# Attention and a routed feed-forward net on one core: three score banks for the row maxima, two for all other products

## What was changed

Three PSUM banks hold scores for the maxima in place of two, and the 32 blocks of 128x512 of a pair are taken in groups of two and one alternately (21 groups in place of 16 steps). Group n waits for the reduction of group n - 2 in place of the one before. A block's bank is its number modulo 3; the other products get two banks in place of three. The step orders of all engines are other ones; TensorE's string has 40 more `M`. The product of the experts' second bias stands at the end of its group in place of its start. SyncE writes the first routing choice out and fetches the masks before it waits for the weights.

```diff
-XB, MAXB, PVB, FB, NFB = 0, 2, 4, 5, 3
+XB, MAXB, PVB, FB, NFB = 0, 2, 5, 6, 2
...
+BLOCKS = 2 * KEYS
+GROUPS = [(k, min(k + (1 if k % 3 == 2 else 2), BLOCKS)) for k in range(BLOCKS) if k % 3 != 1]
+
+
+def bank_free(U, n):
+
+    if n >= 2:
+        return U, n - 2
+    if U == 0:
+        return None
+    return U - 1, len(GROUPS) - (1 if n == 0 else 2)
...
-            keep(0)
-            sp.wait_ge(choice_kept[0], 16)
-            masks(0)
             sp.wait_ge(*pool0.at("b2_bf"))
-            routes(0)
...
+            keep_choice(0)
+            masks(0)
+            routes(0)
+            keep_weight(0)
             weights(0)
...
-                    for n in range(KEYS):
-                        t, half = n // 2, n % 2
+                    for n, blocks in enumerate(GROUPS):
...
-                        if U or n:
-                            pe.wait_ge(*vec0.at("max", *before(U, n)))
-                        for i in range(2):
+                        if bank_free(U, n):
+                            pe.wait_ge(*vec0.at("max", *bank_free(U, n)))
+                        for k in range(*blocks):
+                            t, half, i = k // 4, k // 2 % 2, k % 2
                             r = slice(64 * pr + 32 * i, 64 * pr + 32 * i + 32)
-                            last = mm(psum[:, MAXB + i, :], q_all[r, u, t * P:(t + 1) * P],
+                            last = mm(psum[:, MAXB + k % 3, :], q_all[r, u, t * P:(t + 1) * P],
                                       k_all[r, u, half * 512:(half + 1) * 512], start=True, stop=True)
...
-                            if kind == "beta" and j == 1:
-                                pe.wait_ge(part_loaded, 96)
-                                pe.wait_ge(route_loaded[c // 2], 96)
-                                pe.wait_ge(*pool0.at("w_lo", 4))
-                            mm(psum[:, n, :], b2_part[:, j - 1, o:o + P], route[:, tokens],
-                               start=True, stop=False)
...
                                 if m == MC - 1:
-                                    last.then_inc(*pe0.one(kind, c, it, j))
+                                    if kind == "beta" and j == 1:
+                                        pe.wait_ge(part_loaded, 96)
+                                        pe.wait_ge(route_loaded[c // 2], 96)
+                                    mm(psum[:, n, :], b2_part[:, j - 1, o:o + P], route[:, tokens],
+                                       start=False, stop=True).then_inc(*pe0.one(kind, c, it, j))
...
-                        V.tensor_reduce(half_max[:, pr, n // 2, :, n % 2], psum[:, MAXB:MAXB + 2, :], AXX,
-                                        ALU.max).then_inc(*vec0.one("max", U, n))
+                        bank = MAXB + k % 3
+                        V.tensor_reduce(block_max[:, pr, k:end], psum[:, bank:bank + end - k, :], AXX, ALU.max
+                                        ).then_inc(*vec0.one("max", U, n))
```

More of the change, by code:

```diff
@@ L69 @@
     "pe": (
[L70 to L79, removed]
@@ L80 @@
-        "FFFXXFFFFFFFFFFFFFFXXFFFFXFFXFFFXXFFFFFXXFFFFXFFFFFXXFFFFFXXFFFFFXXFFFFFXXXGGXGGGXXXXGGGGG"
-        "GXGGGGGXGGGGGGGGXXGGXGGGGGGGGGGGGXXGGGGXGGGGXGXXGGGGGXGXGGGXGXGGGGGXXGGGGXXGGGGGXGGGGGXXFF"
-        "FXXXFFFXXGXXXGXGGGGOGGGOOOGGGOO"
+        "SKKKKKKKKKMKSSMMSSGGGGGFMMFFMMSFMMTFSMKKMKMMMKKKMMKKKKMFFFFFFFMFFFMMFFFFFMFFFFFFFFMMMFFFGG"
+        "FFMMXFFFFFFMTFFFFFFXMMTTFFFFFFFFFMXXTMXFFFXXXGMXGGGGXXXGGGGMXXGGGMXGXGGGMXMGXGGGGGGGMXMXGG"
+        "GGGGMGGGMXGGXGGMXMXGGGXMGGGXGGXMXMMXGGGGGXXXXFMXMFFFFFMMXXMXGGMXXXMFFFFMMFFMFFFFFFGMMXGXGM"
@@ new lines @@
+        "MXGXMXXFFFMXFXMXMFFFFGGGGGGMGGGGGGMMMGGGGMXGGGGXXFFFFFFFFFFFFMMXFFXGGMMFFFFFFFFFMMXFFFMMFF"
+        "XMXXMMFFFFFFFXMFFFXMXFXXFFFXMXMFFFFFXMFFFFFMXFFXFFXMXFFFFFXMMFFXXMFFFXXMXFFFTXMXFFMXXFFFFF"
+        "XFFXMXXTGMXXGGGGXXGGGMXXGGGMXGGGGGGGGGGGGGGGXMGGXMMXXGGGGXMXMGGGGGGXMGGGGMXGXGGGMXMXGGGGGM"
+        "XGGGXMXMGGGGGGXXMXMMXGGGGXXMXGGMXXGGGMXGGGGGXXXGGMXFMXXFFFFXFMXXMXXFFMMXXFFFOGGGMXMOGGMMXG"
+        "MXOGMXMXGGGXGOMMFFFFFFFFMFFFFFFXMMFFXFFFFMXXFMXXGGFFMFFFMMXXFFFFFFFFFFXFFFXMMXXFFFFXXFFFMX"
@@ L83 @@
+        "FFFXMXFFFXXXOGMXXGGGMXXGGGXXXGGGMXGGGGMXGGXGMXMGGGGGGGXMMXXGGGGGGGGGGGGGMXMXGGGGMXXGGGGGGG"
+        "MXXGGMXMFXMMXXFFFFFMMXXGXMMFFFXXXFGGGGGMMXXFFFMXFFFXXFFFFFFMMGGGGGGGGMXXXXMFMGFFGMMXFMMXGG"
+        "XGGGGGGGGFFMMFFFFFFFFFXXFFFXFFFFFFFFFFFFXGGFFFXXFFFFFFXFFFFFXFXFFFFXXFFFFXFXXFFFFFXFFFFFXX"
+        "FFFXFFXFFFFXXFXFFFFXFFFFXXXXGXXGGGGGGXGGGGGXGGGGGGGGGGGGGGGGXXXGGGGGXGGGXGGGXGGGGGXXXGGGGG"
+        "GXGGGGGGXXXGGGGGXXGGGGGGXGGXGGGXGGGGXXFXXXFFFFXFXXXGXXGGGGGOGGOGGGOOGOO"
     ),
     "act": (
-        "SSSSTKKKKKKSSGGGGGFFFFSSSTKSSFKSKKKKKKFFFGFXTFTXSXXXXXFXXXGGXXGXGXXXGXFFFXXFFXGGFXFFGXGGXX"
@@ L86 @@
-        "FFGXGGXGGXFGFXXFXFXXXFFXXTFTXXXFXXXXXTXFXXXXGGXGGXXXXGXGXXGXXXXGXFFFXFXFXFFFFFOGGGXGXGXGGG"
-        "GGXFFXXXFGXXFXFXXXXXFXXXXXGGXGXGXXXGFFFXFXFXGFGGXGGXXFFFXGGFXGGGXXFXXFGFXFXXXFXFXXFXXXFXXF"
-        "XXGGXGXGXXXGGXXXGXGXFFFXFXFXGGGGGGOGGGG"
+        "SSSTSKKKKKKSSGGGGGFFFSSSFTFSSKSKKKSKKKKFFFGFXTFTXXXFXXXXXXGGXXGXGXXXGXFFFXFXFXGGXFFFGXGXGX"
+        "XFFGGGXGGXFFGXXFFXXXFFXXXXFXXFXXTTXXFXXXXTXGGGXGXXXGXXXGXXGXXXXGXFFFXFXFXFFFFFOGGGXGXGXGGG"
+        "GGXFFXXXGFXXFXFXXXFXXXXXXXGGXGXXGXGXFFFXFXFXGFGGXGXGXFFFXGGXXFGGGFXXXFFGFXFXXFXXXXFXXXFXFX"
@@ L89 @@
+        "XXGGGXGXXGXXXGXGXXGXFFFXFXFXGGGGGGOGGGG"
     ),
     "vec": (
[L91 to L95, removed]
+        "SSSTSTTFTSSKKKKKKMSSGMSSMSSSSSSSSSSMMMMSSSSMSMMMMMMKKKKMFFMFMMFMMMMMMMMMFFMMMFFTMFTMGGGGFM"
@@ L96 @@
+        "MMFFMMTFMMMMGMMTMMGMMMGGMMGGGXXGGMMFFMTFMMMTTTTTTTMMFMMMMMMFGGMMMMFMMMFMMMMMMMMMMMMMMMMXXM"
+        "FMMMMGMTTMMMFTTTTMGGGMGMFFFFMMMMMFXMMXMMFMMMMMMFFMMMMMFGGMGGGGGGGMGMMGMFFFXXFMMFMMOMMMOOFO"
+        "FMMOMMMMMMMMFMGMMFGMMFFFMGMGGGMMGOFXXMMFMMFMMFGMMGMMGGMMMMMGGGGGMMFFFMMMGMGGFMMMFFXMMMMMXM"
+        "FMMMMGGGGFFFXXFFFFGGFFFFGGGGGGGGGGGGXXFFOOGGOOOGGOO"
     ),
     "pool": (
-        "SSSSTFFFFFFFSFFFGSGGGGGGGGGFFSGFGGFFGFFFFFFFGGGFGGFGGGGGFGGFFFFFFFFFFFGGGGGGGGGGFFFGGGGFFF"
-        "FFFFFFGFGGGFGGGGGGFGGF"
+        "SSSSTFFFFFFFFFSSFGGGGGGGGGGFFFFGSGGGFFFFFFFFFFGGGGGGGGGGFFGGFFFFFFFFFFGGGGGGGGGGFFGGGFFFGF"
@@ L100 @@
+        "FFFFGGGFFFFGGGGGGGFGGF"
     ),
@@ L242, in program @@
         q_less = sb("q_less", [P, S], F16)
-        half_max = sb("half_max", [P, 2, TB, 2, 2], F32)
+        block_max = sb("block_max", [P, 2, BLOCKS], F32)
         less = sb("less", [P, TB, P], F16)
@@ L334, in weights, with keep_choice @@
                     [P, 2, CH])).then_inc(weight_loaded[lane], 16)
-            def keep(b):
+            def keep_choice(b):
                 sp.wait_ge(*act0.at("choice", b))
@@ L339, in keep, with keep_weight @@
                              ).then_inc(choice_kept[b], 16)
+                sp.wait_ge(choice_kept[b], 16)
+            def keep_weight(b):
                 sp.wait_ge(*act0.at("weight", b))
@@ L342, in keep @@
                              ).then_inc(weight_kept[b], 16)
+                sp.wait_ge(weight_kept[b], 16)
             def routes(b):
@@ L359, in _ @@
                     sp.dma_start(b2_part[at:at + E, s, :], b2_bf[:, p, :]).then_inc(part_loaded, 16)
-            sp.wait_ge(weight_kept[0], 16)
+            keep_choice(0)
+            masks(0)
+            routes(0)
+            keep_weight(0)
             weights(0)
@@ L363, in _ @@
             weights(1)
-            keep(1)
-            sp.wait_ge(choice_kept[1], 16)
+            keep_choice(1)
             routes(1)
-            sp.wait_ge(weight_kept[1], 16)
+            keep_weight(1)
             for c in (2, 3):
@@ L588, in experts @@
                                 continue
-                            if kind == "beta" and j == 1:
-                                pe.wait_ge(part_loaded, 96)
-                                pe.wait_ge(route_loaded[c // 2], 96)
-                                pe.wait_ge(*pool0.at("w_lo", 4))
-                            mm(psum[:, n, :], b2_part[:, j - 1, o:o + P], route[:, tokens],
-                               start=True, stop=False)
                             for m in range(MC):
                                 if kind == "beta" and j == 1:
+                                    if m == 0:
+                                        pe.wait_ge(*pool0.at("w_lo", 4))
                                     pe.wait_ge(*vec0.at("masked", c, it, m))
@@ L599, in experts @@
                                 hi, lo = (hid[:, m, part, j - 1, :] for part in range(2))
-                                mm(psum[:, n, :], w_hi[:, a:a + P], hi, start=False, stop=False)
+                                mm(psum[:, n, :], w_hi[:, a:a + P], hi, start=m == 0, stop=False)
                                 yield
@@ L603, in experts @@
                                 yield
-                                last = mm(psum[:, n, :], w_lo[:, a:a + P], hi, start=False,
-                                          stop=m == MC - 1)
```

(11 more changed lines are left out.)

## The computation

```python
def ref(x, ...):                                   # x: (2, 1024, 128) f16
    xn = _layernorm(x)
    q, k, v = split(xn @ w_qkv + b_qkv)            # 8 heads of 16
    attn = softmax(q @ k.T / 4) @ v
    att = attn @ w_proj + b_proj
    logits = gelu(xn @ w_r1 + b_r1) @ w_r2 + b_r2
    top_p, top_i = top_k(softmax(logits), 2)       # the shares are made to sum to 1
    cur, vel = xn, 0
    for _ in range(2):
        ctx = concatenate([cur, vel])
        shared = inl(gelu(ctx @ w_s1 + b_s1) @ w_s2 + b_s2, cur, vel, mu)
        routed = sum over the two experts e of top_p *
                 inl(gelu(ctx @ w1[e] + b1[e]) @ w2[e] + b2[e], cur, vel, mu)
        x_next, vel = sw * shared + (1 - sw) * routed
        halt = sigmoid(gelu(x_next @ w_h1 + b_h1) @ w_h2 + b_h2)
        refined = gelu(x_next @ w_f1 + b_f1) @ w_f2 + b_f2
        cur = cur + halt * refined * integration_weight
    return x + att + cur
```

## Baseline

| | |
|---|---|
| three executions | 399.63, 401.98, 403.19 us |
| the profiled execution | 399.87 us, span 397.9 us |
| TensorE busy (matmuls, 2548) | 356.0 us, 89% |
| TensorE weight loads | 150.1 us, 38% |
| VectorE busy | 305.1 us, 77% |
| ScalarE busy | 311.9 us, 78% |
| GpSimd busy | 127.3 us, 32% |
| granted clock of TensorE | 0.98 of full speed; 0.50 between 40 and 50 us |
| TensorE busy from 0 to 50 us, then 50 to 100 us | 26.8 us, 47.3 us |
| VectorE busy from 250 to 300 us, then 300 to 350 us | 45.3 us, 19.6 us |

### Its profile

One profiled execution on the slowest core, in us unless ns is written; L12 is line 12 of the kernel. 1 busy time (PEld: TensorE's weight loads), 2 busy tenths in 40 slices (PEclk: granted clock), 3 DMA queues, 4 the chain that ended last, 5 costly groups with the idle time before them and its releaser, 6 DMA issues.

```text
span 397.9 us, 6630 instructions
## 1 busy us (share of the span) xinstructions
PE 356.0 (89%) x2548; PEld 150.1 (38%) x2548; DVE 305.1 (77%) x412; ACT 311.9 (78%) x370; POOL 127.3 (32%) x124
## 2 busy tenths in 40 slices
PE   0498499899999999999999999999999979999985
PEld 0242023434333433443443433344434334443443
DVE  4648897899998868899999997899986730091934
ACT  1557565777899998667679998868898988778893
POOL 2354586104024860002300777202312862005000
PEclk9999589999999999999999999999999999999999
DMA  7000433000000000003231000000000000000001
GB/s 287 5 1 3 110 119 105 2 2 1 2 1 2 0 2 1 5 11 109 71 89 54 2 27 2 2 0 28 2 0 1 2 0 2 2 0 2 0 2 54
DMA packets 8399, 10.97 MB, mean 28 GB/s; under 512 B 1529, under 2 KB 5969, under 8 KB 8369
## 3 DMA queue, kind: packets, MB, share of 16 engines
q1 hardware_dynamic: 7920, 10.18, 8.0%
q10 hardware_dynamic: 448, 0.38, 0.3%
HBM read 9.39 MB, written 1.13 MB: 26 GB/s over the span
## 4 chain that ended last, share of the span: by engine, by line
PE 42%; ACT 12%; DVE 5%; issue 4%; ACTq 0%; DVEq 0%
PE psum L499 6%; PE psum L602 6%; PE psum L604 6%; PE psum L600 6%; ACT L680 5%; ACT probs L763 4%; PE psum L514 4%; PE psum L484 3%; PE psum L615 2%; DVE half_max L1034 2%; DVE hid L1092 2%; PE psum L569 2%; PE psum L593 1%; PE psum L627 1%; ACT g L782 1%
## 5 line engine op out<-in xcount | busy, mean ns | idle before, releaser
L1034 DVE TENSOR_REDUCE half_max<-psum 128x2 f32<-128x1024 f32 x128 | 156.1, 1219 | 30.1 <-PE psum L484 27.4
L763 ACT ACTIVATE probs<-psum 128x1024 f16<-128x1024 f32 x128 | 131.1, 1024 | 44.9 <-PE psum L499 39.3
L680 ACT ACT_TABLE_LOAD x61 | 78.3, 1283 | 3.8 <-issue 2.7
L600 PE MATMUL psum<-hid,w_hi 128*128 128x512 f16 x160 | 60.9, 380 | 1.8 <-DVE hid L1092 1.7
L602 PE MATMUL psum<-hid,w_hi 128*128 128x512 f16 x160 | 60.8, 380 | 0.0
L604 PE MATMUL psum<-hid,w_lo 128*128 128x512 f16 x160 | 60.7, 380 | 0.0
L1092 DVE TENSOR_TENSOR hid<-g,mask 128x2048 f16<-128x2048 f16 x32 | 39.9, 1277 | 26.3 <-PE psum L604 25.8
L484 PE MATMUL psum<-k_all,q_all 32*128 32x512 f16 x256 | 52.3, 400 | 8.3 <-DVE half_max L1034 6.5
L499 PE MATMUL psum<-q_less,k_all 32*128 32x512 f16 x256 | 49.9, 384 | 5.1 <-ACT probs L763 4.8
L1298 POOL CAST g<-g 128x512 f16<-128x512 f32 x32 | 24.0, 751 | 87.6 <-ACT g L782 81.9
L514 PEld LDWEIGHTS psum<-v_all,probs 128*128 128x128 f16 x1024 | 39.5, 96 | 30.7 <-issue 13.4
(11 more groups left out here) (150 smaller groups left out, 473.6 us busy)
## 6 DMA issues: line engine op xcount, KB each, us to landing
mask<-choice_rows SPq DMA_DIRECT2D x32, 128.0 KB, 3.5
route_w<-weight_rows SPq DMA_DIRECT2D x4, 512.0 KB, 3.8
beta<-in_w SPq DMA_DIRECT2D x1, 768.0 KB, 6.5
out<-cur SPq DMA_DIRECT2D x3, 256.0 KB, 2.0
x_tok<-in_x SPq DMA_DIRECT2D x2, 256.0 KB, 4.6
alpha<-in_w SPq DMA_DIRECT2D x1, 512.0 KB, 7.3
w<-in_w SPq DMA_DIRECT2D x1, 384.0 KB, 7.5
w<-in_w ACTq DMA_DIRECT2D x1, 336.0 KB, 4.5
```

Of the source, the lines that this page charges most:

```text
L600: mm(psum[:, n, :], w_hi[:, a:a + P], hi, start=False, stop=False)
L680: nc.scalar.add_instruction(mybir.InstLoadActFuncSet(name=nc.get_next_instruction_name(), act_func_set_id=sets[0], engine=mybir.EngineType ...
L763: nc.scalar.activation(probs[:, slot, :, :], psum[:, XB:XB + 2, :], ACT.Exp, scale=HD ** -0.5).then_inc(*act0.one("exp", U, n))
L1034: V.tensor_reduce(half_max[:, pr, n // 2, :, n % 2], psum[:, MAXB:MAXB + 2, :], AXX, ALU.max).then_inc(*vec0.one("max", U, n))
```

## Forecast, written ahead of the run

The prediction took TensorE to bound the kernel and summed -4 (maxima waits) - 1 (choice first) + 5 (extra turns) + 1 (two banks) = +1 us, no distinguishable change. It forecast 402.5 us, range 393 to 411.

## Timing with the edit

The kernel now needs 2.0% more time.

| | before | after |
|---|---|---|
| median (executions) | 402.59 us (4) | 409.97 us (4) |
| lowest to highest | 399.63 to 403.42 us | 409.29 to 411.03 us |
| ratio, 95% interval | | 1.0199 (1.0141 to 1.0257) |
| the profiled execution, its span | 399.87, 397.9 us | 410.06, 408.0 us |
| TensorE busy with matmuls | 356.0 us | 365.5 us |

The kernel is 2% slower (1.4 to 2.6%). On another chip, later, the same pair stood at 409.99 against 400.45 us, ratio 1.0296 (1.0232 to 1.036). A ratio here is that of the mean times of the undisturbed executions, a median is that of all executions, so the two can differ a little.

A forecast was written before the change was run, and what follows sets the result against it.

The forecast's parts named there:

- the strongest way to slower: Short products of the hidden layer, f1, h1, f2, h2 outrun ScalarE with two banks: some 20 half-microsecond waits, 411 us.
- That TensorE bounds the kernel: Whole kernel: TensorE, busy 356.0 of 397.9 us, sets the time; VectorE waits 27.4 us ahead of the reductions.
- 4 us off the waits for the maxima: TensorE, mostly before 60 us: ending strict alternation of score pair and reduction saves 4 us, at most 6.5 us.
- A reduction of one block at 0.68 us, 162 us in all: VectorE's maxima: 88 reductions at 1.219 and 80 at 0.68 us make 162 against 156.1 us; idle time takes it.
- 5 us for 40 more turns of TensorE: TensorE's score products: 40 more turns at 0.23 us are 9 us, 5 us net as neighbouring turns save part.
- 1 us off for the choice that is sent first: Kernel start, where TensorE is half idle: sending the routing choice first saves 1 us.
- 1 us for two banks in place of three: Products other than scores: waits for a 0.69 us gelu add 1 us, as longer expert products hide most.
- A VectorE that never starves and finishes the maxima earlier: VectorE's maxima: the counter-case to the slower outcome, in which the kernel could take 393 us.

## Review

### Why the prediction's range held and its sum did not

The prediction was 402.5 us, 393 to 411, from a sum that came to no change, with chances of about a third each for faster, no change and slower. The measured 409.97 us lies in the range, but only just (one of the four executions took 411.03 us), and the sum was 7.5 us short. What happened is close to what the prediction named as the strongest way to slower.

**The cause.** The largest part of the slowdown that the runs show is the bank that the experts' and all other products gave up to the maxima. A product in a new bank has to wait until ScalarE has read what stood there, and with two banks in turn that read is often still to come: TensorE's waits of this kind went from 3.6 to 9.7 us, while its waits for the maxima fell from 6.5 to 1.9 us. Giving the third bank back in the last fifth alone, with steps and orders untouched, took the kernel from 409.99 to 406.76 us. With the new orders and the two score banks and 16 steps of before, taking the bank away and nothing else took the kernel from 456.2 to 461.4 us and these waits from 1.8 to 7.7 us. In the orders of before (with eight steps moved) the loss of the same bank took the kernel from 407.5 to 489.7 us; the new orders avoid most of that. The stretch behind the last reduction of the maxima shows it too: it lasts 78.6 us before (from 319.3 us to the end), 82.2 us after (from 325.8 us) and 79.5 us with the third bank back, so that 2.7 of its 3.6 us are the bank. Some 6.5 us had been lost ahead of it, and there the share of the bank was not measured by itself. It rests on the waits of this kind, which grew from 2.7 to 6.5 us ahead of that reduction; the 40 further turns of TensorE come on top (below), and what the new orders cost or save by themselves was not measured, as the new orders stall without their banks (456.2 us with those of before).

**That TensorE bounds the kernel**: held. It was busy 356.0 of 397.9 us before and 365.5 of 408.0 us after, and VectorE went on waiting some 27 us for the products of the scores, before and after.

**4 us off the waits for the maxima**: held, 4.6 us (6.5 to 1.9).

**A reduction of one block at 0.68 us, 162 us in all**: held for the single duration (0.684 us) and the sum of durations (107.3 + 54.7 = 162.0 us), but VectorE's busy time in them rose by only 0.7 us, from 156.1 to 156.8, since neighbours overlap. VectorE as a whole was busy 4.8 us longer, which its idle time took, as foreseen.

**5 us for 40 more turns of TensorE**: near. The distances from the start of each score product of the maxima to the start of whatever product came next add to 44.3 us before and 47.6 us after, 3.3 us more, some waiting in both. In the old orders the groups and the third score bank together stood 8.0 us above the kernel without them (497.7 against 489.7, every execution above every one of the other); how much of this the full change pays stays open.

**1 us off for the choice that is sent first**: mis-sized both ways. Alone, with the bias product last, it made the kernel before 0.7% slower; undone in the full change it cost 5.7 us. The trace of the kernel with both undone shows a gap of 3.98 us where the bias product, put first again, waits for the DMAs of the bias, so much of the 5.7 us belongs to the bias product's place; sending the choice first was not measured by itself.

**1 us for two banks in place of three**: this is the step that failed. It said that the longer expert products hide most of the waits. They wait themselves: a group of twelve expert products can't begin before its bank is read, 1.7 us in three waits, besides 3.7 us ahead of the hidden layer and 1.7 us ahead of h1. By TensorE's idle time in the profile the term was 6.1 us (9.7 - 3.6). Put into the sum it gives -4.6 - 1 + 3.3 + 6.1 = +4 us, still short of the 7 to 10 us measured. One reason is that the profile lets a product be busy for 0.38 us, though the next can start 0.22 us after it, so the idle time leaves out the first 0.16 us of a wait (0.77 us counted of 0.93 us lost) and shorter waits altogether. An estimate from the distances of starts in both traces, each held against the same two products undisturbed, has some 7 us of such waits before and some 19 us after. That is more than is missing, and how all terms add up to the 7 to 10 us stays open. Another reason is new single waits, such as 1.7 us ahead of the last transposes of the maxima. The prediction's own figure for the other side was some 20 waits of half a microsecond and 411 us, and 18 waits, 9.7 us and 409.97 us came. That it is so near is in part luck: it named the hidden layer, f1, h1, f2 and h2, which have 5.9 us of the 9.7 us, and the rest stood ahead of the experts' own groups (1.7 us), the shared products (1.1 us), the router's product (0.6 us) and the transposes for the output (0.4 us).

**A VectorE that never starves and finishes the maxima earlier**: did not come. The last of the maxima was reduced at 319.3 us before and at 325.8 us after.

### What to carry to other kernels

Price a bank taken from a rotation by who must read it before it can be written again, not by how long the products in it are: count the products that open a bank and look in the timeline at how far ahead its reader is. An in-order engine near its limit feels the waits of every stream merged into it, so a bank moved from one stream to another can move the wait rather than remove it: here the waits for the maxima and the exponentials fell from 11.3 to 4.7 us and those for ScalarE's reads rose from 3.6 to 9.7 us. The waits by releaser, before and after, tell which. Banks that one stage no longer needs can go to the others from that moment on, which here gave 3.2 us back with no other change. And a hand-made order belongs to its buffers: the new order with the old banks and steps took 456 us (410 with its own), the old order, with eight steps moved, 490 us with two banks (408 with three).

### What the runs showed of the hardware

The kernel in which TensorE was held up more had the lower granted clock. In the old orders with eight steps moved and three banks TensorE was idle for 50.7 of 399.6 us and its clock was 0.98 of full speed; without the third bank it was idle for 105.2 of 486.7 us and its clock 0.92. It stood at 0.5 (1.2 GHz of 2.4) for 19 us in all in the first and for 84 us in the second, there in 16 stretches spread over the whole run, so that the same 160 expert products took 419 ns each against 381 ns (three banks first, then two):

```profile
L600 PE MATMUL psum<-hid,w_hi 128*128 128x512 f16 x160 | 61.0, 381 | 5.1 <-DVE hid L1092 2.4 <-issue 0.9 <-ACT beta L794 0.6
```

```profile
L600 PE MATMUL psum<-hid,w_hi 128*128 128x512 f16 x160 | 67.1, 419 | 30.9 <-ACT alpha L814 16.7 <-ACT gate L814 4.4 <-POOL g16s L1314 3.5
```

The Trainium skill, page "TensorE: Matmul & The Clock Gate", section "A second HAM failure mode: psum-queue depth-cycling", tells of a kernel that cycles through PSUM banks and whose short idle times between groups make the clock go down and up; this trace agrees, with 0.92 against 0.98. It adds to the price of a bank, beyond the waits: these 160 products and the 320 others of the experts' groups were busy for 199.4 us in place of 182.5 us. In the full change itself the clock played no part that can be seen: its two profiled executions had 0.973 and 0.983, and both spans are 408.0 us.
